# Three large product buffers in place of four smaller ones, with the products cut into 19 chunks

### Which function is being tuned?

```python
xw = jnp.einsum('bfd,de->bfe', inputs, w)      # inputs 512 x 40 x 64, w 64 x 64, f32
p = xw[:, PAIR_I, :] * inputs[:, PAIR_J, :]    # the 780 pairs i < j of the 40 fields
return p.reshape(B, -1)                        # 512 x 49920, f32
```

### Which lines change?

The list of fields per chunk and the number of buffers are changed; nothing else is. Buffers are sized by the largest chunk that each holds.

```diff
-CHUNK_FIELDS = [1, 2, 3, 3, 4, 5, 9, 14, 4, 5, 6, 8, 15, 4, 5, 6, 8, 16, 4, 5, 6, 8, 15]
-SLOTS = 4
+CHUNK_FIELDS = [1, 2, 3, 4, 5, 8, 17, 6, 7, 10, 17, 6, 7, 11, 16, 6, 8, 7, 15]
+SLOTS = 3
```

### What does the profiler show before the change?

How to read it: one execution, slowest core, us unless ns; L and a number is a source line. 1 busy time by engine, 2 the same in 40 slices (tenths; PEclk the granted TensorE clock), 3 DMA queues, 4 the chain that set the end, 5 groups by cost and what they waited for, 6 DMA issues and landing times.

```text
span 255.1 us, 1139 instructions
## 1 busy us (share of the span) xinstructions
PE 67.3 (26%) x400; PEld 50.1 (20%) x400; DVE 218.8 (86%) x156; ACT 28.3 (11%) x82; POOL 0.7 (0%) x6
## 2 busy tenths in 40 slices
PE   3899720222452205053720222503000000000000
PEld 2677510111331103032410121302000000000000
DVE  0999999999999999999999999999999999920000
ACT  3344110010310101012111010103000000000000
POOL 1000000000000000000000000000000000000000
DMA  7999999999999999999999999999999999999994
GB/s 270 451 355 416 451 433 435 441 407 467 407 457 408 456 401 479 406 429 434 448 399 460 436 438 417 415 478 413 415 453 434 422 451 424 409 479 421 413 444 197
DMA packets 4053, 107.58 MB, mean 422 GB/s; under 512 B 592, under 2 KB 592, under 8 KB 720
## 3 DMA queue, kind: packets, MB, share of 16 engines
q1 hardware_dynamic: 3888, 107.48, 98.3%
q10 hardware_dynamic: 160, 0.03, 0.1%
HBM read 5.28 MB, written 102.24 MB: 421 GB/s over the span
## 4 chain that ended last, share of the span: by engine, by line
DVE 84%; DMA 2%; issue 2%; DVEq 0%; SPq 0%
DVE products L235 84%; DMA x_sb<-x_dram 2%; DVEq L50 0%; SPq L90 0%; DVEq L228 0%
## 5 line engine op out<-in xcount | busy, mean ns | idle before, releaser
L235 DVE TENSOR_TENSOR products<-xw_sb,x_sb 128x2496 f32<-128x2496 f32 (+12 forms) x156 | 218.8, 1480 | 6.3 <-DMA x_sb<-x_dram 6.3
L137 PE MATMUL xw_ps<-w_twice,xT_sb 64*128 64x64 f32 x312 | 43.4, 430 | 103.4 <-ACT xT_sb L173 103.3
L137 PEld LDWEIGHTS xw_ps<-w_twice,xT_sb 64*128 64x128 f32 x312 | 36.9, 320 | 115.9 <-ACT xT_sb L173 111.0
L181 ACT COPY xw_sb<-xw_ps 128x256 f32<-128x256 f32 x39 | 14.7, 376 | 139.0 <-DVE products L235 128.8
L117 PE MATMUL xT_ps<-ident,x_sb 128*128 128x128 f32 x80 | 26.1, 442 | 3.6 <-DMA x_sb<-x_dram 3.6
L173 ACT COPY xT_sb<-xT_ps 128x256 f32<-128x256 f32 x40 | 15.2, 380 | 4.0 <-PE xT_ps L117 3.7
L117 PEld LDWEIGHTS xT_ps<-ident,x_sb 128*128 128x128 f32 x80 | 12.3, 209 | 7.6 <-issue 3.6
L127 PE MATMUL xw_ps<-w_twice,xT_sb 64*128 64x64 f32 x8 | 2.2, 431 | 1.5 <-DMA w_twice<-w_dram 1.5
L127 PEld LDWEIGHTS xw_ps<-w_twice,xT_sb 64*128 64x128 f32 x8 | 1.9, 320 | 2.1 <-DMA w_twice<-w_dram 1.7
L173 ACT ACT_TABLE_LOAD x1 | 1.3, 1283 | 1.9 <-issue 1.9
L189 ACT COPY xw_sb<-xw_ps 128x128 f32<-128x128 f32 x2 | 0.5, 266 | 3.1 <-PE xw_ps L127 3.1
## 6 DMA issues: line engine op xcount, KB each, us to landing
out_dram<-products SPq DMA_DIRECT2D x3, 5088.0 KB, 25.4
out_dram<-products SPq DMA_DIRECT2D x2, 5120.0 KB, 25.2
out_dram<-products SPq DMA_DIRECT2D x2, 4992.0 KB, 27.2
out_dram<-products SPq DMA_DIRECT2D x2, 4960.0 KB, 17.3
out_dram<-products SPq DMA_DIRECT2D x2, 4896.0 KB, 17.6
out_dram<-products SPq DMA_DIRECT2D x2, 4672.0 KB, 24.1
out_dram<-products SPq DMA_DIRECT2D x2, 3840.0 KB, 22.3
out_dram<-products SPq DMA_DIRECT2D x1, 4736.0 KB, 20.3
```

The source lines that it names most:

```text
L137: last = nc.tensor.matmul(xw_ps[g % 2][:, side, pair * dim:(pair + 1) * dim], xT_sb[d_rows, g % 2, pair, :], w_twice[d_rows, :], start=Tru ...
L181: nc.scalar.copy(xw_sb[:, g * GROUP * dim:(g + 1) * GROUP * dim].rearrange("p (pair side e) -> p side pair e", side=PAIR, e=dim), xw_ps[g ...
L235: last = nc.vector.tensor_tensor(products[slot][:, at:at + later * dim].rearrange("p (j e) -> p j e", e=dim), xw_sb[:, i * dim:(i + 1) * d ...
```

### What were the times without the change?

| | us |
|---|---|
| median of three runs | 256.89 |
| profiled execution, its time | 256.93 |
| profiled execution, its span | 255.1 |
| VectorE busy | 218.8 (86%) |
| TensorE busy | 67.3 (26%) |
| ScalarE busy | 28.3 (11%) |
| DMA moved | 107.58 MB, 422 GB/s over the span |

### What was predicted before the run?

The store queue on the DMA engines was taken to bound the kernel. 256.9 us plus 1.8 us dry plus 1 us store start gave 259.7, lowered to 259.3 us for uneven engines; range 257.0 to 261.0 us.

### What happened to the run time?

Change in run time: +0.3%.

The changed kernel takes 257.62 us (257.57 to 258.39, seven runs) against 256.89 us: a ratio of 1.003, interval 1.002 to 1.004, so 0.73 us slower. The direction was the forecast one, and the time lies in the range, but the forecast loss was 2.4 us.

A forecast was written before the change was run, and what follows sets the result against it.

The forecast's parts named there:

- The bound: Whole kernel: the store queue on sixteen DMA engines sets the end, not VectorE, which finishes near 225 us.
- The place: Eighth new chunk, 213 pairs, ended by VectorE at 78.7 us: engines run dry for 1.8 us, then wait about 1 us.
- the offer: Bytes the engines can move before a chunk's store: input plus earlier pairs, 32.08 MB before the eighth chunk's.
- The free wait for a buffer: At the end, VectorE waits for a buffer with two stores still queued, at no cost.
- the neutral size of stores: All stores: windows show no rate rising with larger chunks, so four stores fewer bring little.
- The step that failed: when the engines run out: Before the 213-pair store: by the windows, engines have moved 26.96 MB by 65 us and all 32.08 MB by 76.9 us.
- The allowance for uneven engines: At the dry stretch: engines drain unevenly and the last starves less, so 259.7 us becomes 259.3 us.

### Why the prediction named the right place and three times the loss

**The bound: right.** The forecast was that the DMA engines set the end, that VectorE's time does not, and that only an interval without stores can cost anything. The sum was 256.9 us, plus 1.8 us in which the engines have nothing to store, plus 1 us until the next store starts, less 0.4 us because the engines drain unevenly: 259.3 us. Measured were 257.62 us. Leaving out 33 products of the 213-pair chunk, so that its store is issued 1.7 us earlier, brought the changed kernel back to 256.72 us (before: 256.89), although VectorE then waited 5.0 us for a buffer in place of 4.2. Cutting only the first 1,032 pairs smaller, with three buffers and the large later chunks kept, gave 256.69 us. Delaying one chunk of the kernel before by an extra multiplication of 40 pairs, with its four buffers and 23 stores, gave 257.71 us. So the cause of the loss is shown from both sides: the store of the 213-pair chunk is issued at 78.5 us, when most engines run out of work from 78.0 us on, and they can begin the new store only at 79.3 us. The hole is 1.3 us for the engines that are free first and 1.06 us for the mean engine; the kernel loses 0.73 us.

**The place: right.** The forecast named the store of 213 pairs as the one that comes late. It also said that the store of the sixth chunk (164 pairs, finished at 51.5 us, the offer used up at 51.3) would lose part of it. It did not: from 30 to 54 us the DMA engines show a full share of 1.02, and by the packet records (the trace's records of single DMA packets) they idled less than 0.01 us each on average in these 24 us. By the same records the offer was used up at 52.3 us and not at 51.3; the store was issued at 51.0 us.

**The free wait for a buffer and the neutral size of stores: right.** VectorE waits 4.2 us before its last chunk, with two stores still queued, and the runs with waits of 5.0 and 3.1 us were as fast as the kernel before. The rate of full stretches is 430 to 434 GB/s with chunks of some 200 pairs, against 429 to 436 before with smaller ones.

**The step that failed: when the engines run out.** The prediction multiplied the GB/s that the profile gives for windows, that is, for stretches of time, to say that the engines would have moved the 32.08 MB on offer by 76.9 us. They began to run out at 78.0 us, 1.1 us later. The windows count a packet whole where it starts: in the changed kernel a stretch of 0.3 us reads a DMA share of 6.38. A running total made from windows therefore stands ahead of what has been moved by what the packets under way have yet to move. The packet records of the kernel before give the size of that lead: with each packet's bytes spread evenly over its time, 26.50 MB had been moved by 65 us, where the prediction's windows add up to 26.96. The 0.46 MB between them are 1.1 us at 429 GB/s, which is the whole error. Two smaller terms also made the hole smaller than forecast: VectorE ended the chunk at 78.45 us, not 78.7, and the engines began 0.8 us after the issue, not 1.0. Together 1.1, 0.25 and 0.2 us turn the forecast hole of 2.8 us into the 1.3 us that was there. The thinness of the margin made this matter: the loss is a small difference between two times near 78 us, and an error of 1% in either is as large as the result.

On the start of a store, the Trainium skill ("DMA: Bandwidth & Descriptors", Specifications) states about 0.6 us to the first byte for a DMA issued by SyncE; the traces here show 0.8 us, three times (issues at 57.89, 78.48 and 81.12 us, packets from 58.7, 79.3 and 81.9 us).

**The allowance for uneven engines: right in kind, sized roughly.** It took off 0.4 us; the traces show 1.3 us at the first engines, 1.06 at the mean, and 0.73 in the time. One engine was still at work on the store ahead, which landed at 80.4 us, and lost nothing there. It does not follow that only the last engine's loss counts. With the same store delayed by another 2.64 us, by an extra multiplication of 38 pairs, the span of the profiled execution rose by 2.7 us (the median time by 3.07, its four runs lying 1.1 us apart), more than the 2.0 us or so which that last engine can have lost. The mean hole grew by 2.58 us, from 1.06 to 3.64, so the mean fits better than the last engine. It is no exact rule: with 33 products left out, the engines idled 0.29 us each at another store, around 65 us, and the time of that execution, 256.72 us, does not show it. The engines start level after a hole and are uneven again by the end; why was not tried. Against the kernel before, the small hole costs 0.3 us less than its mean. Against the two kernels with three buffers and without this hole (256.72 and 256.69 us) it costs 0.90 and 0.93 us, which is nearer; that these two are faster than the kernel before is not shown, as their intervals include 1.

### What carries over to other kernels?

Where a DMA queue sets the end and its producer is only slightly faster, the margin is the backlog at the moment when each chunk is handed over: a chunk may be as large as the backlog allows, so ramp sizes up with it (153, 155, 175, 203 kept the engines full here, 164, 175, 213 did not). Compare, chunk by chunk, the time of issue plus the start of a transfer with the time at which the store ahead ends on the first engine, read from packet ends and not from a sum of windows; the landing is that of the last engine, here 80.4 us where the first engines ended at 78.0. Waits of the producer for a buffer of 3 to 5 us were free here, with two stores queued.

### What did the runs show of the hardware?

The sixteen engines finish a store unevenly (the 175-pair store ahead of the hole ends between 78.0 us on the first engine and 79.9 on the last), and a hole levels them: after 79.6 us in the changed kernel they work in step, which the windows show as alternating full and empty stretches (0.3 us at a share of 6.38, then 1.4 us at 0.09). The packets of a 213-pair store (rows of 54.5 KB) and of a 96-pair store (24.6 KB) moved at 27.1 and 26.95 GB/s an engine, the same to within 1%, so the size of these stores mattered mainly through the time at which they were issued. The Trainium skill ("DMA: Bandwidth & Descriptors", Specifications) gives 435 GB/s as the ceiling of the fabric; the longest full stretches agree, with 430 and 434 GB/s over 66 and 75 us in the changed kernel. The 440 GB/s from 30 to 54 us are no contradiction, as packets are counted whole where they start: 16 packets of 41 KB at an edge are 27 GB/s over 24 us.
